# Starting the mixture-of-experts tiles and routing the last batches in another place of a fused decoder

## What was changed

The first four card gathers and the first two row gathers move from the beginning of the tiles' steps in pass 18 to the end of the routing's steps in pass 17 (three more r in GpSimd's string of pass 17 beside the change of order). TensorE's first tile step gets a wait of its own for the linear attention's last output, whose PSUM banks the tiles take over. 22 tiles instead of 14 are interleaved with pass 18, the card gathers run further ahead of the tiles (12 ahead of the loop over the tiles where it was 6), and the eight p steps of GpSimd (each scatters one pair of late cards), which stood in a row, stand one before each two x. VectorE's p steps, which stood in runs of 2, 12, 8 and 31, stand in runs of 4, 11, 11, 12, 10 and 5 with two x (one tile) between them. All the strings of pass 18 but SyncE's are rewritten. The work of each tile and of the routing is the same.

```diff
--- before.py
+++ after.py
which stood in runs of 2, 12, 8 and 31, stand in runs of 4, 11, 11, 12, 10 and 5 with two x (one tile) between them -52,7 +52,7 which stood in runs of 2, 12, 8 and 31, stand in runs of 4, 11, 11, 12, 10 and 5 with two x (one tile) between them
 N_LATE = NJ - N_SURE
 N_OUT = 4
 N_FIRST = N_SURE - N_OUT
-N_DRAIN = 14
+N_DRAIN = 22
 WIDE = KD * 2 * FF + FF // P * D
 CAP = B * S + P
 DUMP = B * S
which stood in runs of 2, 12, 8 and 31, stand in runs of 4, 11, 11, 12, 10 and 5 with two x (one tile) between them -264,7 +264,7 which stood in runs of 2, 12, 8 and 31, stand in runs of 4, 11, 11, 12, 10 and 5 with two x (one tile) between them
         added = sem("added")
         out_stored = sem("out_stored")
         PLAN_SURE, PLAN_LATE = 17, 18
-        CHUNK = 2
+        CHUNKS = [0, 4, 12] + list(range(14, N_SURE + 1, 2))
         N_PADS = 3
         N_CARDS = [2 * TB * (hi - lo) for lo, hi in GROUPS]
         LAST = B - 1 + max(LAG.values())
which stood in runs of 2, 12, 8 and 31, stand in runs of 4, 11, 11, 12, 10 and 5 with two x (one tile) between them -627,11 +627,11 which stood in runs of 2, 12, 8 and 31, stand in runs of 4, 11, 11, 12, 10 and 5 with two x (one tile) between them
             def sure_at(j):
                 return j if j < N_FIRST else j - (NJ - N_OUT) + N_FIRST
 
-            def sure_cards(c):
-
-                if c:
-                    pool.wait_ge(cards_in[0], 16 * CHUNK * c)
-                for k in range(CHUNK * c, CHUNK * (c + 1)):
+            def sure_cards(lo, hi):
+
+                if lo and lo in CHUNKS:
+                    pool.wait_ge(cards_in[0], 16 * lo)
+                for k in range(lo, hi):
                     j = k if k < N_FIRST else k - N_FIRST + NJ - N_OUT
                     pool.indirect_dma_start(cards[:, j, :], None, cards_dram[:, :],
                                             bass.IndirectOffsetOnAxis(ap=card_row[:, k:k + 1], axis=0)).then_inc(cards_in[0], 16)
which stood in runs of 2, 12, 8 and 31, stand in runs of 4, 11, 11, 12, 10 and 5 with two x (one tile) between them -639,7 +639,7 which stood in runs of 2, 12, 8 and 31, stand in runs of 4, 11, 11, 12, 10 and 5 with two x (one tile) between them
             def gather(j, q):
 
                 if j < N_FIRST or j >= NJ - N_OUT:
-                    pool.wait_ge(cards_in[0], 16 * CHUNK * (sure_at(j) // CHUNK + 1))
+                    pool.wait_ge(cards_in[0], 16 * min(hi for hi in CHUNKS if hi > sure_at(j)))
                 else:
                     pool.wait_ge(cards_in[1], 16 * N_LATE)
                 if j >= 2:
which stood in runs of 2, 12, 8 and 31, stand in runs of 4, 11, 11, 12, 10 and 5 with two x (one tile) between them -679,30 +679,35 which stood in runs of 2, 12, 8 and 31, stand in runs of 4, 11, 11, 12, 10 and 5 with two x (one tile) between them
             def route():
 
                 yield from scatter_cards(0)
-
-            def late():
-
-                yield from scatter_cards(1)
-
-            def tiles():
-
+                pool.wait_ge(carded, 16 * N_CARDS[0])
+                pool.wait_ge(plan_step, PLAN_SURE)
+                sure_cards(0, 2)
+                yield
+                sure_cards(2, 4)
+                yield
                 after(pool, tC1, "rows_out", GROUPS[0][1], 0)
                 after(pool, tC1, "stored", GROUPS[0][1], 0)
-                pool.wait_ge(carded, 16 * N_CARDS[0])
-                pool.wait_ge(plan_step, PLAN_SURE)
-                for j in range(4):
-                    if j % CHUNK == 0:
-                        sure_cards(j // CHUNK)
-                        yield
+                for j in range(2):
+                    gather(j, j)
+                yield
+
+            def late():
+
+                yield from scatter_cards(1)
+
+            def tiles():
+
+                for lo in range(4, 12, 2):
+                    sure_cards(lo, lo + 2)
+                    yield
+                for j in (2, 3):
                     gather(j, j % 2)
                     yield
-                sure_cards(2)
-                yield
                 for j in range(N_DRAIN):
                     gather(j + 4, j % 2)
                     yield
-                    if (j + 3) * CHUNK < N_SURE:
-                        sure_cards(j + 3)
+                    if 2 * j + 12 < N_SURE:
+                        sure_cards(2 * j + 12, 2 * j + 14)
                         yield
                     scatter(j, j % 2)
                     yield
which stood in runs of 2, 12, 8 and 31, stand in runs of 4, 11, 11, 12, 10 and 5 with two x (one tile) between them -717,8 +722,6 which stood in runs of 2, 12, 8 and 31, stand in runs of 4, 11, 11, 12, 10 and 5 with two x (one tile) between them
             for j in range(N_DRAIN, NJ):
                 if j + 4 < NJ:
                     gather(j + 4, j % 2)
-                if (j + 3) * CHUNK < N_SURE:
-                    sure_cards(j + 3)
                 scatter(j, j % 2)
 
 
which stood in runs of 2, 12, 8 and 31, stand in runs of 4, 11, 11, 12, 10 and 5 with two x (one tile) between them -1354,6 +1357,7 which stood in runs of 2, 12, 8 and 31, stand in runs of 4, 11, 11, 12, 10 and 5 with two x (one tile) between them
 
             def tiles():
 
+                after(pe, tL, "x_out", B, 0)
                 pe.wait_ge(plan_step, PLAN_SURE)
                 rows_T(0, 0)
                 yield
which stood in runs of 2, 12, 8 and 31, stand in runs of 4, 11, 11, 12, 10 and 5 with two x (one tile) between them -1894,11 +1898,13 which stood in runs of 2, 12, 8 and 31, stand in runs of 4, 11, 11, 12, 10 and 5 with two x (one tile) between them
 }
 DRAIN = {
     "SP": "dd",
-    "Pool": "dxddxxxxxxxxxxxxdxxxxxxxxxxxxxxxxxxxxxxxxxxxxxxxxxppppppppxxx",
-    "ScalarE": "dddxddxxxddxxxdxxdxxxxdxxdxxpxxxxxxxxxxxxxxxxxxxxxxxxxxxxxxxxxxxxxxx",
-    "TensorE": "ddddxdxdxdxdxxdxdxxdxxdxdxxdxxxxxdxxdxxxxxxxxxxxxxxxxxxxxxxxxxxxxxxxxxxxxxxxxxxxxxxxxxp",
-    "VectorE": "ddddddddxddxddxxddxddxdddxxdxppxppppppppppppxxppppppppxxxxxxxxxxxxxxxxpppppppppppppppppppppppppppppp"
-               "p",
+    "Pool": "dxddxxxxxxxxxxxxxxdxxxxxxxxxxxxxxxxpxxpxxpxxpxxpxxpxxpxxpxxxxxxxxxxxxxxxxxxx",
+    "ScalarE": "xdxddxxddxxxxddxxxdxxdxxxxdxdxxpxxxxxxxxxxxxxxxxxxxxxxxxxxxxxxxxxxxxxxxxxxxxxxxxxxxxxxxxxxxxxxxxxxxx"
+               "",
+    "TensorE": "dxdxxdxdxdxdxdxxdxxdxdxxdxxdxdxxdxxxxxdxdxxxxxxxxxpxxxxxxxxxxxxxxxxxxxxxxxxxxxxxxxxxxxxxxxxxxxxxxxxx"
+               "xxxxxxxxxxxxxxxxxxxxxxxxxxx",
+    "VectorE": "ddddxxddddxddxddxddxddxxdddxxdppppxxpppppppppppxxpppppppppppxxppppppppppppxxppppppppppxxpppppxxxxxxx"
+               "xxxxxxxxxxxxxxxxx",
 }
 ROUTE = {
     16: {
which stood in runs of 2, 12, 8 and 31, stand in runs of 4, 11, 11, 12, 10 and 5 with two x (one tile) between them -1911,7 +1917,7 which stood in runs of 2, 12, 8 and 31, stand in runs of 4, 11, 11, 12, 10 and 5 with two x (one tile) between them
     },
     17: {
         "SP": "ddDD",
-        "Pool": "drcrrdrdrcrcrrdD",
+        "Pool": "drcrrdrdrcrcrrrrrdD",
         "ScalarE": "ccdddccddcccddddddcDDD",
         "TensorE": "ddccdcddcddcdcdcdcddcddccdcdcDD",
         "VectorE": "ccrrrdrdrdrrdrrcrrcrrddrcrcdrdrccddddcddcddcdddccccccdcDD",
```

More of the change, by code:

```diff
@@ L681, in route @@
                 yield from scatter_cards(0)
+                pool.wait_ge(carded, 16 * N_CARDS[0])
[4 more added lines that the diff above has]
+                yield
+                after(pool, tC1, "rows_out", GROUPS[0][1], 0)
+                after(pool, tC1, "stored", GROUPS[0][1], 0)
+                for j in range(2):
+                    gather(j, j)
+                yield
             def late():
@@ L687, in tiles @@
             def tiles():
-                after(pool, tC1, "rows_out", GROUPS[0][1], 0)
-                after(pool, tC1, "stored", GROUPS[0][1], 0)
-                pool.wait_ge(carded, 16 * N_CARDS[0])
-                pool.wait_ge(plan_step, PLAN_SURE)
-                for j in range(4):
-                    if j % CHUNK == 0:
-                        sure_cards(j // CHUNK)
-                        yield
+                for lo in range(4, 12, 2):
+                    sure_cards(lo, lo + 2)
+                    yield
+                for j in (2, 3):
                     gather(j, j % 2)
                     yield
-                sure_cards(2)
-                yield
                 for j in range(N_DRAIN):
```

## The program it belongs to

```python
# x: 16 batches x 256 tokens x 256 features, float32; ctx: 16 x 77 x 256
x = x + L0_attn(layernorm(x))            # 16 heads of 16, window of the last tokens      (lane A)
x = x + L0_xattn(layernorm(x), ctx)      # cross attention over 77 context tokens          (lane C0)
x = x + L0_ffn(layernorm(x))             # one ternary 256x256 matrix                      (lane C0)
x = x + L1_attn(layernorm(x))            # causal linear attention, rotary positions       (lane L)
x = x + L1_xattn(layernorm(x), ctx)      # cross attention, masked                         (lane C1)
x = x + L1_ffn(layernorm(x))             # mixture of experts, below

def L1_ffn(x):                           # E = 8 experts, H = 256, I = 512, K = 2
    probs = softmax(einsum('bsh,eh->bse', x, router_w))
    weights, indices = top_k(probs, 2)
    weights = weights / (weights.sum(-1) + 1e-6)
    gate, up = split(einsum('bsh,ehi->bsei', x, w13), 2)
    y = einsum('bsei,eih->bseh', silu(gate) * up, w2)
    y_sel = take_along_axis(y, indices[..., None], axis=2)
    return (y_sel * weights[..., None]).sum(axis=2)
```

## The kernel as it stood

| | |
|---|---|
| median of 3 runs | 1779.78 us (1774.15 to 1786.42) |
| the profiled execution's own time | 1773.42 us |
| its span in the profile | 1771.6 us |
| its mean granted TensorE clock | 0.955 of full speed |
| PE busy | 1570.4 us (89%) |
| PEld busy | 1177.3 us (66%) |
| DVE busy | 958.4 us (54%) |
| ACT busy | 775.9 us (44%) |
| POOL busy | 650.8 us (37%) |

### Its profile

The page is one execution under the profiler, slowest core; times in us unless marked ns, Lnnn a source line. Parts: engine busy times, 40 slices in busy tenths (PEclk is TensorE's granted clock), DMA queues, the critical chain, the costliest instruction groups (busy, mean ns, idle before and its releaser), DMA issues. The chain is left out here.

```text
span 1771.6 us, 30819 instructions
## 1 busy us (share of the span) xinstructions
PE 1570.4 (89%) x9786; PEld 1177.3 (66%) x9787; DVE 958.4 (54%) x2138; ACT 775.9 (44%) x1771; POOL 650.8 (37%) x934
## 2 busy tenths in 40 slices
PE   6678899999999999999999999676699789999995
PEld 5566687777877877877878778463466456566563
DVE  1235776777777767767778777755232322222220
ACT  3235366465464564664654645333233123333331
POOL 2112313224224134132242241276258754444442
PEclk9879999999999999999999999787799899999998
DMA  6311111111111111111111111310413242222224
GB/s 211 81 17 19 17 21 30 30 15 25 30 23 25 29 24 25 21 28 29 14 29 27 23 26 30 147 17 1 164 39 46 22 44 43 45 44 42 44 45 112
DMA packets 202123, 75.49 MB, mean 43 GB/s; under 512 B 166404, under 2 KB 196724, under 8 KB 200276
## 3 DMA queue, kind: packets, MB, share of 16 engines
q1 hardware_dynamic: 180160, 51.01, 12.9%
q0 software_dynamic: 16960, 18.73, 7.3%
q10 hardware_dynamic: 4948, 5.05, 0.8%
HBM read 47.56 MB, written 31.35 MB: 45 GB/s over the span
## 5 line engine op out<-in xcount | busy, mean ns | idle before, releaser
L1331 PE MATMUL ps<-w_experts,hT 128*128 x568 | 263.3, 606 | 4.6 <-issue 3.0
L604 POOL TENSOR_TENSOR s_C<-s_C,small_C 128x616 f32<-128x616 f32 x64 | 78.0, 1219 | 384.7 <-DVE small_C L1551 384.6
L1835 DVE SCALAR_TENSOR_TENSOR th<-th,ps 128x512 f32<-128x512 f32 x71 | 48.8, 688 | 299.4 <-ACT th L923 299.2
L1331 PEld LDWEIGHTS ps<-w_experts,hT 128*128 128x128 f32 x568 | 103.3, 192 | 114.2 <-issue 114.2
L1352 PE MATMUL ps<-w_experts,innerT 128*128 x568 | 139.2, 389 | 9.0 <-ACT innerT L953 7.7
L1135 PEld LDWEIGHTS ps<-vmain_C,pT_C 128*128 128x128 f32 x1024 | 129.0, 196 | 23.0 <-ACT pT_C L819 12.9
L1135 PE MATMUL ps<-vmain_C,pT_C 128*128 128x34 f32 x1024 | 133.1, 276 | 9.8 <-ACT pT_C L819 9.7
L1120 PE MATMUL ps<-kbd_C,qT_C 64*128 64x308 f32 x512 | 106.7, 495 | 39.4 <-ACT qT_C L798 17.8
L811 ACT ACTIVATE s_C<-s_C 128x512 f32<-128x512 f32 x128 | 81.7, 638 | 112.3 <-POOL s_C L604 63.8
L1352 PEld LDWEIGHTS ps<-w_experts,innerT 128*128 128x128 f32 x568 | 105.4, 196 | 22.7 <-issue 10.6
L648 POOL DMA_INDIRECT hin<-rows,cards x71 | 69.8, 983 | 133.9 <-DMA sum_scratch<-y,cards 106.7
(11 more groups left out here) (274 smaller groups left out, 3525.5 us busy)
## 6 DMA issues: line engine op xcount, KB each, us to landing
w_experts<-in_w SPq DMA_DIRECT2D x8, 1024.0 KB, 9.4
vw_A<-v_scratch SPq DMA_DIRECT2D x256, 22.0 KB, 1.9
w<-in_proj SPq DMA_DIRECT2D x4, 1024.0 KB, 8.2
x_A<-in_x SPq DMA_DIRECT2D x16, 256.0 KB, 2.8
v_scratch<-v_A SPq DMA_DIRECT2D x16, 256.0 KB, 2.2
kbd_C<-keys_of_context SPq DMA_DIRECT2D x256, 9.6 KB, 1.7
sum_scratch<-x_out_C SPq DMA_DIRECT2D x16, 256.0 KB, 2.2
rows<-h_C SPq DMA_DIRECT2D x16, 256.0 KB, 2.2
```

The source lines that it names most:

```text
L604: pool.tensor_tensor(t["s"][:, u % 2], t["s"][:, u % 2], mx.unsqueeze(2).broadcast_to([P, HH, SC]), ALU.subtract).then_inc(s["shift_p"], 1)
L1331: last = pe.matmul(gu[:, q, g], hT[:, q, k], w13(e, k, g), start=(k == 0), stop=(k == KD - 1))
```

## Measured

New time over old: 0.9954, so close to no change.

The changed kernel takes 1770.41 us (median of 20 runs, 1762.11 to 1777.08) where the kernel before, run beside it, takes 1778.67 us (20 runs, 1770.07 to 1786.42). The ratio is 0.9954 with a 95% interval of 0.9937 to 0.9972: some 8 us or 0.5% faster, a third of the 26 us that were forecast.

A forecast was written before the change was run, and what follows sets the result against it. From about 1300 us the time is nearly TensorE's own work, so only its filled idle or slow-clock time counts: 1779.8 - 10 (start of the last pass) - 16 (late routing) = 1754 us, range 1739 to 1772.

The forecast's parts named there:

- the late routing: 1380 to 1450 us: TensorE's waits for `inner` and `hin` and its slow clock; 16 of 24 us counted as won.
- the 24 us: Late routing, 1380 to 1450 us: TensorE idle for 18.1 us, and clock of 0.83 and 0.90 costing some 6 us.
- VectorE's planning: Late routing: TensorE waits 6.57 us for `inner` while VectorE plans in one go; some eleven short steps fit beside a tile.
- The start of the last pass: 1260 to 1300 us: TensorE idle 10.4 and 3.3 us, slow clock 7.5 us; early rows win 10 of 21 us.
- The feared stall: Last cross attention: tile steps placed ahead of its steps stall TensorE and ScalarE, gaps only move, about 1785 us.

## Looking back

### Why the prediction held in direction and missed in size

**Main cause.** The change wins 8 us by the medians (0.9954 of the time before, interval 0.9937 to 0.9972) and 9.7 us by the two traces, counted from a common landmark at the head of the last pass. 26 us were forecast. The time of 1770.41 us lies inside the stated range of 1739 to 1772 us, but at its very end. Most of the missing part is in the late routing, which stayed bound by GpSimd. There TensorE takes an expert tile each 5.82 us, while GpSimd, with the card gathers, the row gather, the add and on average 1.5 pairs of late scatters, needed 10.0 us for one from the first pair on. Moving the eight pairs to tiles 14 to 21, where no cards are gathered, made a tile with its pair 5.85 us on GpSimd and the kernel 1751.79 us (ratio 0.9843, interval 0.9804 to 0.9882), 17.3 us less than the changed kernel by the traces. Putting additions of nearly the same length (2.38 us for a pair's 2.55) on GpSimd in the old places, with the pairs still moved, took 13.8 us of that back.

**The late routing, 16 us counted, 3.9 us came.** The prediction said that one pair of scatters per tile, about 2.5 us of GpSimd, fits beside a tile of some 7 us. This is the step that failed. The pair's cost was right, 2.55 us. But a tile is 5.82 us, readable from the tiles' distance before the change, and GpSimd's other work in a tile that still gathers cards, which the sum left out, is 5.82 us too (1348.06 to 1353.88 before the change, with nothing but issue gaps between the instructions), so not even one pair fits. And it was not one pair: the order string has a pair before each two steps, and a tile is three steps of GpSimd until the card gathers end. With the pairs in a row, as before the change, and all else changed, the time was the same within 2 us (ratio 0.9962, the changed kernel 0.9954): where GpSimd is the limit, the order of its work does not matter, the sum does. From tile 12 to tile 24 TensorE was idle for 18.4 us before the change and still for 15.4 us after it.

**A loss that the prediction did not name.** Part of the 24 us that it counted as idle or slow there came from neither VectorE nor the scatters. While SyncE wrote the late tiles' pads, two adds of results landed after 8.3 and 10.5 us where 3.8 us is the median; ScalarE waited for them, and TensorE for ScalarE (3.88 us before the change, 2.50 us after it, 2.89 us with the pairs moved later). That the pads' small DMAs slow the adds is read from their standing side by side in the traces; no run changed them.

**VectorE's planning.** The prediction said that the wait of 6.57 us for `inner` would go with the planning steps cut into runs of about eleven. That was right; after the change TensorE never waits for `inner` in this stretch. But VectorE's gap had covered part of GpSimd's: of the eight pairs of scatters, which held GpSimd from 1383.53 to 1403.70 us, the first 7.4 us ran before TensorE's wait for `inner` ended. With all changed but the pairs in a row as before, tiles 12 to 24 took 92.7 us instead of 97.4. So the rest of the change brings 4.7 us there, and the spreading of the pairs nothing. That the cut planning is what brings them is likely, as it alone touches a wait of that stretch, but no run changed it by itself.

**The start of the last pass, 10 us counted, 6.9 us came.** The mechanism was right, the size too large. The first tile's rows are transposed 6.9 us behind the landmark instead of 18.7. The third step of the first tile is 13.0 us ahead, but that of tile 7 only 6.9 us. From tile 0 to tile 7 it took 54.8 us where it had been 48.7, because tile 0 now stands ahead of a round of the last cross attention's steps (two score multiplications, a group of transposes and one of value multiplications, some 3.9 us of TensorE) that it had stood behind. That part of the early lead is order and not time won; the other 2.2 us were not separated. Up to tile 7 TensorE is idle for 3.7 us instead of 9.4 and busy for 67.7 us instead of 69.0, at a granted clock of 0.92 instead of 0.86: that is the 6.9 us. With the early gathers alone taken back to the start of the last pass the kernel took 1783.02 us (ratio 1.0032, interval 1.0010 to 1.0055), some 13 us more than the changed one, so without the rows' early arrival the whole gain is lost: in the new order TensorE transposes the first rows ahead of an attention step and stands still until they land.

**The feared stall.** The prediction's strongest way to the other side was that tile steps placed ahead of the last attention's stall TensorE, with about 1785 us. It did not come with the change (its transposes of `hin` wait for nothing at the start). It is what the run with the rows gathered later showed: 7.48 and 4.94 us of waiting for `hin`, the attention's last transposes 64.6 us behind the landmark instead of 51.2, and 1783 us. That this is so near to 1785 us is partly luck, as no sum stood behind that number.

### What to carry to other kernels

Before interleaving work into a helper engine's program, add up that engine's time per tile, issue gaps included, and compare it with the tile's period on the engine that is to be kept full; if it is above, spreading the work only moves the wait; what takes it away is a stretch where the sum fits. Count how many entries of an order string make up one tile in each phase: the same "one in three" is 1.5 per tile in one phase and one in the next. When two waits on different engines overlap, the removal of one yields only what the other does not cover.

### What the runs showed of the hardware

An indirect DMA of 128 small rows mostly costs GpSimd 0.95 to 1.00 us of its own time and a gap of 0.30 us, so one each 1.27 us, whether it gathers 1 KB rows or scatters cards of 8 bytes; an adding one 1.6 us. The Trainium skill, in Perfetto Trace Analysis, section "Optimizing DMA Performance", names such a case: the sequencer of the issuing engine full of DMA slices, a window that is descriptor generation and not movement. The trace agrees as far as it shows this: from 1380 to 1400 us after the change the share of the DMA engines is 0.30 while GpSimd is busy for 15.83 of 20 us.

One stretch did show landings much later than the rest: while SyncE wrote the pads in nine small DMAs (1408.76 to 1417.71 us before the change), the adds of results issued at 1407.89 and 1417.00 us landed after 8.3 and 10.5 us, where 3.8 us is the median. With the pairs moved later the pads are written from 1442.27 us on, and it falls on tiles 22 to 26, which take 31.0 us (189.54 - 158.56) instead of some 24. No run took it apart.

The executions differ by up to 11 us before the last pass begins (the landmark at 1264.64, 1264.73, 1271.21, 1271.68, 1275.80 and 1275.82 us in the six traces), though the instructions up to pass 17 are the same; in the pair compared above the difference stands with a lower granted clock in the first 200 us (0.84 against 0.89). That is as large as the whole effect of this change, so one profiled span against another (1771.6 and 1769.0 us) would have shown a quarter of it.
